# A transformer block's down projection: three fp32r products replaced by one native fp32 product

**Profiler page.** One profiled execution on the slowest core, in us unless ns is written; L12 is line 12 of the kernel. 1 busy time (PEld: TensorE's weight loads), 2 busy tenths in 40 slices (PEclk: granted clock), 3 DMA queues, 4 the chain that ended last, 5 costly groups with the idle time before them and its releaser, 6 DMA issues. The chain is left out here.

```text
span 259.5 us, 4639 instructions; the slowest of 8 cores (253.4 to 259.5 us)
## 1 busy us (share of the span) xinstructions
PE 239.2 (92%) x1450; PEld 211.4 (81%) x1450; DVE 217.3 (84%) x482; ACT 131.1 (51%) x249; POOL 169.0 (65%) x196
## 2 busy tenths in 40 slices
PE   7889979899979999999999999999999788999984
PEld 6863658888758998999799989989999667889873
DVE  3579995788997899989889999888899896897861
ACT  2154443537658766736658486443536335445330
POOL 7344552808586835896975489698477969674461
PEclk9689995599999999999999999999999999999999
DMA  6995000110002000000110000200000200101002
GB/s 174 292 325 195 3 1 0 39 45 1 1 3 81 1 0 3 0 3 1 28 57 0 1 4 0 81 0 3 1 4 0 81 3 0 42 4 40 0 0 83
DMA packets 3488, 10.36 MB, mean 40 GB/s; under 512 B 644, under 2 KB 900, under 8 KB 3208
## 3 DMA queue, kind: packets, MB, share of 16 engines
q1 hardware_dynamic: 3464, 10.06, 11.9%
HBM read 7.96 MB, written 2.10 MB: 39 GB/s over the span
## 5 line engine op out<-in xcount | busy, mean ns | idle before, releaser
L1262 PE MATMUL bank<-wgu_hi,tailT_hi 128*128 128x352 f32 x128 | 42.6, 333 | 2.6 <-issue 1.6
L1262 PE MATMUL bank<-wgu_hi,tailT_lo 128*128 128x352 f32 x128 | 41.3, 323 | 0.0
L1262 PE MATMUL bank<-wgu_lo,tailT_hi 128*128 128x352 f32 x128 | 41.2, 322 | 0.0
L647 POOL TENSOR_TENSOR hq<-hq_t,hq_ds 128x704 f32<-128x704 f32 (+1 forms) x17 | 24.4, 1435 | 22.3 <-DVE hq_t L1229 22.3
L638 POOL TENSOR_TENSOR hq_v<-hh,hq_r 128x704 f32<-128x704 f32 (+1 forms) x17 | 22.6, 1330 | 12.9 <-DVE hq_r L1215 12.9
L1262 PEld LDWEIGHTS bank<-wgu_hi,tailT_hi 128*128 128x128 f32 x128 | 24.0, 188 | 5.3 <-DVE hh L1190 2.0
L855 ACT ACTIVATE sg<-bank 128x352 f32<-128x352 f32 x32 | 14.8, 463 | 21.2 <-PE bank L1262 19.4
L1262 PEld LDWEIGHTS bank<-wgu_lo,tailT_hi 128*128 128x128 f32 x128 | 24.1, 188 | 0.1
L1262 PEld LDWEIGHTS bank<-wgu_hi,tailT_lo 128*128 128x128 f32 x128 | 24.0, 188 | 0.0
L846 ACT ACTIVATE tailT_hi<-bank 128x512 fp32r<-128x512 f32 (+1 forms) x18 | 9.9, 549 | 26.1 <-PE bank L1498 21.3
L1190 DVE TENSOR_TENSOR hh<-sg,bank 128x352 f32<-128x352 f32 x32 | 16.5, 515 | 4.4 <-ACT sg L855 2.0
(11 more groups left out here) (201 smaller groups left out, 762.2 us busy)
## 6 DMA issues: line engine op xcount, KB each, us to landing
x_in<-in_x SPq DMA_DIRECT2D x4, 512.0 KB, 3.3
out<-y_out SPq DMA_DIRECT2D x7, 256.0 KB, 2.1
gu_x<-in_gate_up_raw SPq DMA_DIRECT2D x2, 512.0 KB, 7.9
qk_w<-in_qk_pack SPq DMA_DIRECT2D x1, 1024.0 KB, 9.0
m_rest<-in_mod_rest SPq DMA_DIRECT2D x1, 1024.0 KB, 14.0
v_w<-in_v_pack SPq DMA_DIRECT2D x1, 768.0 KB, 15.9
dn_x<-in_down_raw SPq DMA_DIRECT2D x1, 704.0 KB, 18.0
m_first<-in_mod_first SPq DMA_DIRECT2D x1, 512.0 KB, 5.8
```

Of the source, the lines that this page charges most:

```text
L647: pool.tensor_tensor(blocks(hq[:, t % 2, c]), blocks(hq_g[:, c]), spread(hq_ds[:, t % 2, g]), ALU.mult).then_inc(S["hq_ready"], 1)
L1262: last = pe.matmul(out_, a, w, start=n == 0, stop=n == len(pairs) - 1)
```

**Starting point.**

| what | before |
| --- | --- |
| time, median of 3 executions | 260.5 us (259.99 to 278.36) |
| time of the profiled execution | 261.35 us |
| span of its slowest core, which the profile shows | 259.5 us |
| spans of its 8 cores | 253.4 to 259.5 us |
| TensorE matmuls busy | 239.2 us (92%), 1450 instructions |
| VectorE busy | 217.3 us (84%), 482 instructions |
| GpSimd busy | 169.0 us (65%), 196 instructions |
| ScalarE busy | 131.1 us (51%), 249 instructions |

**Computes.**

```python
def fp4_linear(x, w):
    xq = fp4_quant_dequant(x)
    wq = fp4_quant_dequant(w)
    return jnp.einsum('bsk,nk->bsn', xq, wq)
gate = fp4_linear(x, w_gate)
y = fp4_linear(x, w_up)
h = jax.nn.silu(gate) * y
return fp4_linear(h, w_down)
...
h = _layernorm(x, axis=-1) * (1 + cb) + sb
x = x + gb * _L0_ffn_ref(h, L0_ffn_w_gate, L0_ffn_w_up, L0_ffn_w_down)
```

**Patch.** The down weights and the turned hidden tile are kept as plain fp32, with no high and low parts, and each of the six chunks is one native fp32 matmul. The tail of the hidden tile gets a tile of its own (`tailH`) and a copy of its own on ScalarE; the input part of the same bank is still split. The last chunk takes 128 rows: the last 128 of the 704 columns, with zeros in the weight's first 64 rows. A small VectorE memset ahead of each group of `bn_aggr` is dropped. The lists of all engines are laid out anew (not shown).

```diff
-        wdn = [sb(f"wdn_{n}", [P, DC, D], F32R) for n in ("hi", "lo")]
+        wdn = sb("wdn", [P, DC, D])
...
-        tailT = [sb("tailT_hi", [P, 2, 2 * KC, P], F32R)]
+        tailT = [sb("tailT_hi", [P, 2, KC, P], F32R)]
+        tailH = sb("tailH", [P, 2, KC, P])
...
-        hqT = [sb(f"hqT_{n}", [P, 2, DH, P], F32R) for n in ("hi", "lo")]
+        hqT = sb("hqT", [P, 2, DH, P])
...
+            link(pool.memset(wdn[0:P - DTAIL, DC - 1], 0.0))
...
             def turn_tail(hidden, x):
...
+                if hidden:
+                    b, t = hidden
+                    reached(act, "dn_mm", b, 2 * T, 2 * t, 4)
+                    act.activation(tailH[:, t % 2], turned_[:, 0:KC], ACT.Copy).then_inc(S["tail_h_ready"], 1)
                 if x:
-                    reached(act, "up_mm", x[0], 2 * T, 2 * x[1] + 1, 4)
-                if hidden:
-                    reached(act, "dn_mm", hidden[0], 2 * T, 2 * hidden[1], 4)
-                act.activation(tailT[0][:, slot, chunks], tail_bank(x)[:, cols].rearrange("p (k r) -> p k r", r=P),
-                               ACT.Copy).then_inc(S["tail_hi_ready"], 1)
+                    b, t = x
+                    reached(act, "up_mm", b, 2 * T, 2 * t + 1, 4)
+                    act.activation(tailT[0][:, t % 2], turned_[:, KC:], ACT.Copy).then_inc(S["tail_hi_ready"], 1)
...
-                dve.memset(wait_pad[:, 2 * n - 2 + k:2 * n - 1 + k], 0.0)
...
-            def turn_tail(hidden, x):
-
-                slot, chunks, cols = tail_slot(hidden, x)
-                reached(dve, "tail_hi_ready", *tail_event(hidden, x))
-                dve.tensor_tensor(tailT[1][:, slot, chunks], tail_bank(x)[:, cols].rearrange("p (k r) -> p k r", r=P),
-                                  tailT[0][:, slot, chunks].bitcast(F32), ALU.subtract).then_inc(S["tail_lo_ready"], 1)
+            def turn_tail(_, x):
+
+                b, t = x
+                reached(dve, "tail_hi_ready", b, T, t)
+                dve.tensor_tensor(tailT[1][:, t % 2], tail_bank(x)[:, KC * P:].rearrange("p (k r) -> p k r", r=P),
+                                  tailT[0][:, t % 2].bitcast(F32), ALU.subtract).then_inc(S["tail_lo_ready"], 1)
...
-            def turn_hidden(b, t):
-
-                reached(dve, "hqT_hi_ready", b, T, t)
-                dve.tensor_tensor(hqT[1][:, t % 2], q_bank[:].rearrange("p (k r) -> p k r", r=P),
-                                  hqT[0][:, t % 2].bitcast(F32), ALU.subtract).then_inc(S["hqT_lo_ready"], 1)
...
                     for j in range(DH, DC):
-                        w = DTAIL if j == DC - 1 else P
-                        last = pe.transpose(turned_[0:w, (j - DH) * P:(j - DH + 1) * P],
-                                            hq[:, t % 2, j * P:j * P + w], ident[:])
+                        first = min(j * P, I - P)
+                        last = pe.transpose(turned_[:, (j - DH) * P:(j - DH + 1) * P],
+                                            hq[:, t % 2, first:first + P], ident[:])
...
                 t, h = th_
                 if h == 0:
-                    reached(pe, "hqT_hi_ready", b, T, t)
-                    reached(pe, "hqT_lo_ready", b, T, t)
+                    reached(pe, "hqT_ready", b, T, t)
                 else:
-                    reached(pe, "tail_hi_ready", b, T, t, -2)
-                    reached(pe, "tail_lo_ready", b, T, t, -2)
+                    reached(pe, "tail_h_ready", b, T, t)
                     reached(pe, "f_o_ready", b, T, t, 1)
-                pairs = []
                 for j in range(DH) if h == 0 else range(DH, DC):
-                    rows_ = slice(0, DTAIL if j == DC - 1 else P)
-                    parts, k = (hqT, j) if h == 0 else (tailT, j - DH)
-                    pairs += three(parts, wdn, (rows_, t % 2, k), (rows_, j))
-                for n, (a, w) in enumerate(pairs):
-                    last = pe.matmul(d_bank[:, 0:D], a, w, start=h == 1 and n == 0,
-                                     stop=h == 0 and n == len(pairs) - 1)
+                    a = hqT[:, t % 2, j] if h == 0 else tailH[:, t % 2, j - DH]
+                    last = pe.matmul(d_bank[:, 0:D], a, wdn[:, j], start=j == DH, stop=j == DH - 1)
                 last.then_inc(S["dn_mm"], 1)
```

More of the change, by code:

```diff
@@ L45 @@
[L45 to L49, removed]
@@ new lines @@
+        h_fit:0:1.- x_fit:0:3 project_qk:2:0 x1_stats:1:0 h_fill:0:1.- modulate:1:0 project_qk:2:1 x_fill:0:3
+        modulate:1:1 project_qk:2:2 project_qk:2:3 h_fit:0:2.- residual:0:0 shift:2:0 shift:2:1 x1_stats:1:1 x_fit:1:1
+        h_fill:0:2.- x_fill:1:1 shift:2:2 shift:2:3 h_fit:0:3.- modulate:1:2 residual:0:1 h_fill:0:3.- modulate:1:3
+        stats:3:0 h_fit:1:0.- x_fit:1:3 y_stats:2:0 h_fill:1:0.- y_stats:2:1 residual:0:2 x_fill:1:3 h_fit:1:1.-
+        project_qk:3:0 x1_stats:2:0 project_qk:3:1 h_fill:1:1.- project_qk:3:2 project_qk:3:3 modulate:2:0 modulate:2:1
@@ new lines @@
+        x1_stats:2:1 residual:0:3 x_fit:2:1 h_fit:1:2.- shift:3:0 modulate:2:2 modulate:2:3 h_fill:1:2.- x_fill:2:1
+        residual:1:0 h_fit:1:3.- h_fill:1:3.- shift:3:1 residual:1:1 shift:3:2 shift:3:3 x_fit:2:3 h_fit:2:0.-
+        x_fill:2:3 h_fill:2:0.- y_stats:3:0 h_fit:2:1.- residual:1:2 x1_stats:3:0 h_fill:2:1.- residual:1:3 modulate:3:0
+        modulate:3:1 y_stats:3:1 h_fit:2:2.- x_fit:3:1 h_fill:2:2.- x1_stats:3:1 x_fill:3:1 h_fit:2:3.- modulate:3:2
+        modulate:3:3 h_fill:2:3.- residual:2:0 residual:2:1 x_fit:3:3 h_fit:3:0.- x_fill:3:3 h_fill:3:0.- h_fit:3:1.-
@@ L58 @@
+        residual:2:2 h_fill:3:1.- residual:2:3 h_fit:3:2.- residual:3:0 h_fill:3:2.- h_fit:3:3.0 h_fit:3:3.1
+        h_fill:3:3.0 h_fill:3:3.1 residual:3:1 residual:3:2 residual:3:3""",
     "scalar": """
@@ new lines @@
+        spread_r:0:0 fold_v:0:0 turn_r:0:0 w_turn:0:0 stats_join:1:0 w_turn:0:1 spread_ln:0:0 norm:1:0 norm:1:1 norm:1:2
+        norm:1:3 turn_h:1:0 y_join:0:0 w_turn:0:2 w_turn:0:3 y_join:0:1 project_qk:1:0 project_qk:1:1 x1_join:0:0
+        modulate:0:0 project_qk:1:2 project_qk:1:3 keep:0:0 modulate:0:1 w_turn:0:4 x1_join:0:1 spread_g:1:0
+        spread_r:1:0 x_size:0:0 fold_v:1:0 turn_r:1:0 keep_late:0:0 turn_tail:-:0.0 modulate:0:2 modulate:0:3 x_size:0:1
+        gate_up:0:0.0 w_turn:0:5 gate_up:0:0.1 stats_join:2:0 x_size:0:2 spread_ln:1:0 norm:2:0 turn_tail:-:0.1 norm:2:1
@@ new lines @@
+        norm:2:2 norm:2:3 h_size:0:0.- gate_up:0:1.0 turn_h:2:0 gate_up:0:1.1 y_join:1:0 y_join:1:1 turn_hidden:0:0
+        project_qk:2:0 project_qk:2:1 turn_tail:0.0:0.2 h_size:0:1.- project_qk:2:2 x1_join:1:0 project_qk:2:3
+        gate_up:0:2.0 modulate:1:0 x_size:0:3 modulate:1:1 gate_up:0:2.1 turn_hidden:0:1 spread_g:2:0 turn_tail:0.1:0.3
+        x1_join:1:1 fold_v:2:0 h_size:0:2.- spread_r:2:0 gate_up:0:3.0 modulate:1:2 x_size:1:1 turn_r:2:0 gate_up:0:3.1
+        turn_hidden:0:2 modulate:1:3 turn_tail:0.2:1.0 gate_up:1:0.0 h_size:0:3.- gate_up:1:0.1 keep:1:0 turn_hidden:0:3
@@ new lines @@
+        stats_join:3:0 spread_ln:2:0 y_join:2:0 turn_tail:0.3:1.1 norm:3:0 norm:3:1 h_size:1:0.- norm:3:2 gate_up:1:1.0
+        norm:3:3 y_join:2:1 turn_h:3:0 x_size:1:3 gate_up:1:1.1 turn_hidden:1:0 project_qk:3:0 turn_tail:1.0:1.2
+        project_qk:3:1 h_size:1:1.- x1_join:2:0 project_qk:3:2 modulate:2:0 project_qk:3:3 gate_up:1:2.0 turn_hidden:1:1
+        modulate:2:1 gate_up:1:2.1 x1_join:2:1 turn_tail:1.1:1.3 spread_r:3:0 spread_g:3:0 modulate:2:2 h_size:1:2.-
+        gate_up:1:3.0 modulate:2:3 x_size:2:1 fold_v:3:0 keep_late:1:0 turn_r:3:0 gate_up:1:3.1 turn_hidden:1:2
@@ new lines @@
+        turn_tail:1.2:2.0 h_size:1:3.- gate_up:2:0.0 gate_up:2:0.1 turn_hidden:1:3 keep:2:0 turn_tail:1.3:2.1 x_size:2:3
+        gate_up:2:1.0 y_join:3:0 h_size:2:0.- gate_up:2:1.1 turn_hidden:2:0 turn_tail:2.0:2.2 h_size:2:1.- x1_join:3:0
+        modulate:3:0 gate_up:2:2.0 spread_ln:3:0 gate_up:2:2.1 modulate:3:1 turn_hidden:2:1 y_join:3:1 turn_tail:2.1:2.3
+        h_size:2:2.- gate_up:2:3.0 x_size:3:1 gate_up:2:3.1 x1_join:3:1 modulate:3:2 turn_tail:2.2:3.0 keep_late:2:0
+        modulate:3:3 h_size:2:3.- gate_up:3:0.0 turn_hidden:2:2 gate_up:3:0.1 turn_tail:2.3:3.1 x_size:3:3 h_size:3:0.-
@@ L149 @@
-        gate_up:3:0.0 gate_up:3:0.1 turn_hidden:2:3 down:2:2.1 turn_tail:2.3:3.1 down:2:2.0 gate_up:3:1.0 gate_up:3:1.1
-        down:2:3.1 turn_tail:3.0:3.2 turn_hidden:3:0 down:2:3.0 gate_up:3:2.0 gate_up:3:2.1 down:3:0.1 turn_tail:3.1:3.3
-        turn_hidden:3:1 down:3:0.0 gate_up:3:3.0 gate_up:3:3.1 turn_hidden:3:2 turn_tail:3.2:- down:3:1.1 down:3:1.0
-        down:3:2.1 down:3:2.0 turn_tail:3.3:- turn_hidden:3:3 down:3:3.1 down:3:3.0""",
+        attend:1:0 turn_tail:-:0.0 attend:1:1 gate_up:0:0.0 project_o:1:0 gate_up:0:0.1 spread_ln:1:0 project_o:1:1
@@ new lines @@
+        turn_tail:-:0.1 project_o:1:2 project_o:1:3 turn_h:2:0 gate_up:0:1.0 gate_up:0:1.1 turn_hidden:0:0
+        project_qk:2:0 turn_tail:0.0:0.2 project_qk:2:1 project_qk:2:2 project_qk:2:3 gate_up:0:2.0 spread_g:2:0
```

(53 more changed lines are left out.)

164 lines of the change are left out of this document (60 added, 104 removed).

**Predicted.** TensorE was taken to set the pace, except in the first sixth and last tiles, where it waits on VectorE, ScalarE and GpSimd. Terms 2 - 3.6 - 1 - 0.5, about 3 us less: 257.5 us, range 251.5 to 263.5.

**After the run.** Change in run time: -1.2%.

The changed kernel takes 257.05 us, median of 4 executions, against 260.26 us for 4 of the kernel before on the same chip: a ratio of 0.9875, 95% interval 0.9853 to 0.9898 from three executions of each. The 3.2 us are well outside the spread of these.

What follows compares the result with a forecast made beforehand.

Steps and rivals of the forecast that it cites:

- TensorE sets the pace after the first sixth: Where the change acts, TensorE's work is nearly time; it waits only in the first sixth and the last tiles.
- The native product costs 2 us more: Down projection on TensorE: six native chunks 2.19 to 2.73 us a tile against 2.33; 2 us more over 16 tiles.
- the rival by which the time would be 266 us: Down projection: native fp32 costs 0.91 us a pair, 6.4 us more, and VectorE's relief hides; chance of slower 0.12.
- VectorE loses some 10 us: Over 16 tiles VectorE drops the hidden tile's low part (0.32 us) and about half of each tail's 0.62 us.
- That relief gives 0.6 us in each of the last six tiles, 3.6 us: In the last six or so tiles, where TensorE waits for the quantising chain, VectorE's relief saves 3.6 us.
- About 1 us for a shorter last tile, memsets and low weights: About 1 us saved by a shorter last tile and the dropped memsets and low weights.
- The new lists count 0.5 us: The new lists of the engines counted as 0.5 us saved, for ScalarE gets 16 more copies.

**Why the prediction was right in its time and wrong in its reasons.**

The kernel was forecast to go from 260.5 to 257.5 us and measured 257.05 us (ratio 0.9875, interval 0.9853 to 0.9898). The sum came out, but not by its terms: that it came within half a microsecond is luck.

The main cause of the 3.2 us is the new order of the lists, most of which pays only because VectorE's low parts are gone. The native product with the old lists, with VectorE relieved just the same (203.0 us instead of 217.3), measured 1.0014 (0.9969 to 1.0059) of the time before: no gain. The new lists with the old three products measured 1.0525 (1.0414 to 1.0636), though with VectorE's low parts at places that I chose. The gain of the whole lies in two places:

- **The set-up of batch 0**, from the first projection matmul to the first gate matmul. Before, TensorE waits there 0.73 to 1.39 us for a VectorE step behind the state products, and on six of the seven ordinary cores its granted clock then falls to a mean of 0.66 to 0.96 in a 5-us stretch (full speed is 2.4 GHz, the lower level 1.2 GHz). The new lists put two weight transposes of TensorE there, with one fill of GpSimd and one VectorE step moved, and the clock of no core falls there; the set-up is 0.6 us shorter (49.5 to 48.9). With those moves alone undone, the changed kernel has the fall on 8 of 8 cores, 2.7 us more of set-up, and 0.9991 (0.9957 to 1.0025) of the time before: nothing measurable is left of the gain, though this kernel also has waits that the one before has not. The moves alone in the old kernel do not measurably shorten its time (0.9997, 0.9959 to 1.0034). The profile before also has a long core, its slowest, with a set-up of 55.4 us; there one VectorE step took 4.42 us instead of 0.93. Such a core turned up in three profiles with the new set-up too, so its absence from the profile after shows no gain of the change. The clock gate page of the Trainium skill ("TensorE: Matmul & The Clock Gate", section "What's actually happening") says that the throttled state is the default and activity releases it; the trace agrees on that long core: after TensorE had been busy for 2.50 us of 5, the next 10 us were granted 0.50.
- **The stretch from the first gate matmul to the end.** It fell from 173.5 to 171.1 us, of which 0.7 us are a late fall of the clock on five of the 8 cores before and on one after; on cores without it the stretch is 1.7 us shorter. That needs both halves of the change: 173.3 us with the native product and the old lists, 188.0 us with the new lists and the old products. With a VectorE step of the low part's size put back into the changed kernel, it took 181.3 us. The waits ahead of TensorE in it fell from about 6.4 to 4.1 us. One piece is identified: a down step moved behind a turn fills a wait of 1.65 us for the low part of an input tile, and putting it back costs 0.8 us. The other 0.9 us, and why the clock falls late on fewer cores, are not traced to single moves and stay open.

Point by point:

- *TensorE sets the pace after the first sixth.* Right for the middle. But the first sixth was left out of the sum, and 0.6 us of the gain lie there on ordinary cores. The clock row of the page showed two slices at half speed in it, which the forecast didn't use; they belong to the long core, and only the other cores' clocks show what the change could gain.
- *The native product costs 2 us more (2.19 to 2.73 us a tile against 2.33).* The mechanism was right, the size off. A tile takes 1.73 + 0.86 = 2.59 us in the chain, which against 2.33 would be 4.2 us more over 16 tiles. But 2.33 us was too low a price for the old product, for it was read off the chain, which shows only part of a step: from start to start the old tail pair held TensorE for 1.08 us and the four chunks for 1.53 (medians over the tiles), 2.61 us. The native ones take 0.86 + 1.73 = 2.59 us by the same medians. So the term was 0 us and not +2, and the rival by which the time would be 266 us, at 0.91 us a pair, fell with it. The Trainium skill counts four passes for true fp32 ("FP8 and Floating Point Precision", section "TensorE Precision Notes"); by that an estimate from the 1.42 us of three passes is 1.89 us for four chunks, and the trace, which decides, has 1.73.
- *VectorE loses some 10 us.* It lost 15.4 us (217.3 to 201.9). The 0.32 us for the low part of the hidden tile was again a piece of the chain; the step took 0.68 us.
- *That relief gives 0.6 us in each of the last six tiles, 3.6 us.* **This is the step that failed.** With the low parts gone and the old lists the stretch went from 173.5 to 173.3 us: TensorE waited almost as long as before in the order that it had (about 6.05 against 6.4 us). In the changed kernel the gain arose in one step, 1.6 us at the twelfth tile of 16, where new lists and relief act together, and not by 0.6 us a tile.
- *About 1 us for a shorter last tile, memsets and low weights.* The last tile takes 15.21 us before and 15.24 us after; nothing came from it. With the native product and the old lists it took 14.79 us, but the stretch as a whole was no shorter for it on cores at the same clock.
- *The new lists count 0.5 us.* The second half of the failure: without them there is no gain, and with them 3.2 us. They were counted as a detail, for what 16 more copies cost ScalarE.

**What to carry to other kernels.**

When a change frees an engine and lays out its lists anew, forecast the two apart: ask which recorded wait of the pacing engine the freed time ends, and whether the order lets that engine reach its next step any sooner; here 14 us less VectorE work in the old order was worth nothing measurable. Read the granted clock's row as closely as the busy rows, and on all cores, for the slowest core of one profile can be an accident: here it held 0.8 us of an apparent 1.4. Look at what TensorE did ahead of a fall: moving work that has to be done anyway (two weight transposes and two other steps) into a wait took the fall away without a single matmul less. A list that is tight around a lighter engine is also brittle: 10.9 us of VectorE work put back into it cost 12 to 13 us. And price a step from start to start: a piece of the chain can be only part of it (0.91 us for 1.09).

**What the runs showed of the hardware that was not expected.**

A wait needn't be long for the clock to fall, and the same wait needn't make it fall. On cores 1, 2 and 3 of the kernel before it fell after waits of only 0.74 to 0.76 us, on core 4 it stayed up after one of 0.75 us at the same matmul, and the changed kernel's waits of 0.84 to 0.93 us in the set-up were followed by no fall. Late in the kernel before, all 8 cores waited 1.65, 0.79 and 1.06 us (to 0.01 us) ahead of the same three matmuls; the clock then fell on five of them and not on three.

A VectorE subtraction of 128x512 fp32 takes different times by where its operands lie, and with two SBUF operands the time also varies. The added step's own records, with two SBUF operands and then with one in PSUM (ns min/median/max):

```profile
L1231 DVE TENSOR_TENSOR spare<-wgu_hi,wgu_lo x16: 677/982/1660, 97.8 to 259.8; 128x512 f32<-128x512 f32 x16
```

```profile
L1232 DVE TENSOR_TENSOR spare<-bank,hqT x16: 674/682/693, 99.0 to 262.1; 128x512 f32<-128x512 f32 x16
```

The shortest are alike (677 and 674 ns), but only the form with two SBUF operands stretches, to 1660 ns. The long cores of the set-up have the same with a 128x768 step of two SBUF operands: 0.93 to 1.10 us on 75 of the 80 profiled cores and 4.41 to 4.43 us on five; on one of these, core 7 of the kernel before, it began at 32.60 us and ended at 37.02, while GpSimd worked without a gap from 30.82 to 36.19. The Trainium skill ("SBUF — State Buffer", section "SBUF: two separate sides") says that a VectorE operation with two SBUF inputs and a GpSimd operation that reads SBUF hold a shared pair of ports one at a time; the spread fits that, but no run here took GpSimd away, so it isn't shown.

In a run of fp32r matmuls, those around a chunk with 64 rows started further apart in the kernel before: 0.21 us from the full chunk ahead into it, 0.22 to 0.23 us to its second matmul, 0.12 us to its third, and 0.21 us to what follows, where the matmuls inside a run of full chunks started 0.12 us apart. Two native chunks of 128 rows (0.85 us) cost less than the old tail pair (1.09 us).
